# An SSD-and-experts kernel: ScalarE's Relu ahead of the decay exponentials, reordered queues, and a second sum bank for the last sequence

### Which function is being tuned?

```python
# attention part, per sequence (8 sequences of 512 tokens, width 128), h = rmsnorm(layernorm(x))
proj = h @ w_in_proj                       # z 256, x 256, B 512, C 512, dt 8
x = silu(causal_conv(x, 4 taps) + conv_b)
dt = softplus(dt_raw @ w_dt + b_dt); dt_h = mean of dt over each head's 32 columns
lcs = cumsum(dt_h * -exp(A_log))           # per chunk
M = exp(where(lower triangle, lcs_i - lcs_j, -inf))
y = (M * (C @ B.T)) @ x  +  exp(lcs) * C @ state;   state = exp(lcs_last) * state + (M_last * x).T @ B
x = x + residual + (rmsnorm((y + D * x) * silu(z)) @ w_out_proj)
# feed-forward part, f = layernorm(x), 2 shared and 4 routed experts of 128 -> 512 -> 128
weights = softmax(f @ gate_w + gate_b); top 2 of 4 are kept
shared = mean over 2 experts of relu(f @ sw1 + sb1) @ sw2 + sb2
routed = sum over kept experts of weight * (relu(f @ rw1 + rb1) @ rw2 + rb2)
out = x + shared + routed
```

### What was edited?

On ScalarE, `relu` of a slot now comes ahead of the half chunk of decay exponentials (`next_decays`), and ahead of two B copies and the copies of x tokens in slots 5 and 6. On the DMA queue, the `seg` transfer of chunk 2 is issued ahead of the broadcast of the gate weights (`wbc`). On TensorE, the cumulative sums (`lcs`) go from slot 7 to slot 8, and projections 12 and 13 change places. On VectorE, `norm2_apply` goes behind `act_low` in slot 1, the second convolution is done in slot 1 whole, and `dt_clamp` goes to slot 3. For the last sequence alone, sums alternate between MAIN[3] and FOUT (`sum_bank`), and the last addition is made on VectorE (`last_term`). A few steps of the opening change places.

```diff
--- before.py
+++ after.py
@@ -287,7 +287,9 @@
 
         def made(s, j):
 
-            return nth(s, 14, ((j + 2) % 4 if is_seq(s, 0) and j < 4 else j) + 1)
+            if is_seq(s, 0):
+                return nth(s, 14, ((j + 2) % 4 if j < 4 else j) + 1)
+            return nth(s, 14, (25 - j if j > 11 else j) + 1)
 
         def bodies(eng, opening, body):
 
@@ -300,6 +302,10 @@
             body(n_seq - 1, n_seq - 2, n_seq - 3)
             body(None, n_seq - 1, n_seq - 2)
             body(None, None, n_seq - 1)
+
+        def sum_bank(s, b):
+
+            return MAIN[3] if is_seq(s, n_seq - 1) and (b < 8 or b // 4 in (3, 5)) else FOUT
 
         def block_at(i, prev, older):
 
@@ -372,6 +378,10 @@
                 if s is not None and not is_seq(s, n_seq - 1):
                     sp_eng.wait_ge(xr_ready, nth(s, 4, 4))
                     sp_eng.dma_start(x_in[:], x_dram[s + 1]).then_inc(x_loaded, 16)
+                if s is not None:
+                    sp_eng.wait_ge(mg_ready, nth(s, 8, 2))
+                    sp_eng.wait_ge(xw_ready, nth(s, 6, 2))
+                    segments(s, 2)
                 if prev is not None:
                     if (v := nth(prev, 4, 0)) is not None:
                         sp_eng.wait_ge(term_ready, v)
@@ -380,10 +390,9 @@
                                      gk_dram.rearrange("(c q) t -> c q t", c=NCH)[:, 0:NE, :].rearrange("c e t -> c (e t)").partition_broadcast(P))\
                         .then_inc(wbc_in, 16)
                 if s is not None:
-                    for c in (2, 3):
-                        sp_eng.wait_ge(mg_ready, nth(s, 8, 2 * c - 2))
-                        sp_eng.wait_ge(xw_ready, nth(s, 6, 2 * c - 2))
-                        segments(s, c)
+                    sp_eng.wait_ge(mg_ready, nth(s, 8, 4))
+                    sp_eng.wait_ge(xw_ready, nth(s, 6, 4))
+                    segments(s, 3)
                     sp_eng.wait_ge(cte_ready, nth(s, 3, 1))
                     sp_eng.wait_ge(state_step, nth(s, 8, 3))
                     growth_rows(s, 3)
@@ -579,7 +588,7 @@
 
             def g_transposes(s, prev):
                 if s is not None:
-                    pe.wait_ge(c2_ready, nth(s, 3, 2))
+                    pe.wait_ge(c2_ready, nth(s, 3, 3))
                 pe.wait_ge(gate_kept, nth(prev, 1, 1))
                 for c in range(NCH):
                     ins = mm(MAIN[2][32 * c:32 * c + 32, 0:P], kept[:, c * NE:c * NE + 32], ident[:], start=True, stop=True)
@@ -599,20 +608,24 @@
                 g, k = divmod(b, NF)
                 begins = b in (0, 8, 12, 16, 20)
                 ends = b in (7, 11, 15, 19, 23)
-                if b == 0:
+                last = is_seq(prev, n_seq - 1)
+                if b == 0 and last:
+                    pe.wait_ge(mg_ready, nth(prev, 8, 8))
+                if b == (8 if last else 0):
                     if (v := nth(prev, 4, 0)) is not None:
                         pe.wait_ge(term_ready, v)
-                if b == 8:
+                if b == (12 if last else 8):
                     pe.wait_ge(shared_ready, nth(prev, 1, 1))
-                if b in (12, 16, 20):
-                    pe.wait_ge(term_ready, nth(prev, 4, b // 4 - 2))
+                if b in ((16, 20) if last else (12, 16, 20)):
+                    pe.wait_ge(term_ready, nth(prev, 4, b // 4 - (3 if last else 2)))
+                dst = sum_bank(prev, b)
                 r = b % RING
                 pe.wait_ge(act_l_ready, nth(prev, NBLK, b + 1))
                 if is_seq(prev, 0) and b == 0:
                     pe.wait_ge(w2l_set, NG)
-                mm(FOUT[:], w2h[:, g, k, :], act_l[:, r, :], start=begins, stop=False)
-                mm(FOUT[:], w2l[:, g, k, :], act_h[:, r, :], start=False, stop=False)
-                mm(FOUT[:], w2h[:, g, k, :], act_h[:, r, :], start=False, stop=ends).then_inc(second_done, 1)
+                mm(dst[:], w2h[:, g, k, :], act_l[:, r, :], start=begins, stop=False)
+                mm(dst[:], w2l[:, g, k, :], act_h[:, r, :], start=False, stop=False)
+                mm(dst[:], w2h[:, g, k, :], act_h[:, r, :], start=False, stop=ends).then_inc(second_done, 1)
 
             def fold_gate():
 
@@ -664,9 +677,11 @@
                 if i == 7:
                     proj(s, 10)
                     proj(s, 11)
+                if i == 8:
                     lcs(s)
-                if i in (8, 9):
-                    proj(s, i + 4)
+                    proj(s, 13)
+                if i == 9:
+                    proj(s, 12)
                 if i >= CHUNKS_FROM:
                     c, step = divmod(i - CHUNKS_FROM, 3)
                     if step == 0 and c < NCH - 1:
@@ -738,10 +753,10 @@
                 proj(0, 8)
                 proj(0, 9)
                 lcs(0)
+                proj(0, 10)
+                proj(0, 11)
                 x_tokens(0, 0)
                 x_tokens(0, 1)
-                proj(0, 10)
-                proj(0, 11)
                 proj(0, 12)
                 proj(0, 13)
                 for c in range(NCH):
@@ -844,7 +859,7 @@
                 act.wait_ge(second_done, nth(prev, NBLK, 8))
                 if (v := nth(prev, 1, 0)) is not None:
                     act.wait_ge(outT_psum, v)
-                nc.scalar.activation(acc, FOUT[:], ACT.Identity, bias=b2sum[:], scale=0.5).then_inc(shared_ready, 1)
+                nc.scalar.activation(acc, sum_bank(prev, 0)[:], ACT.Identity, bias=b2sum[:], scale=0.5).then_inc(shared_ready, 1)
 
             def decays(s, c, hf):
                 if hf == 0:
@@ -880,15 +895,13 @@
                 if i == 4:
                     b_copy(s, 0)
                     b_copy(s, 1)
-                if i in (5, 6):
-                    b_copy(s, i - 3)
-                    xs_copy(s, i - 5)
-                if i in (7, 8, 9):
-                    c_copy(s, i - 6)
                 if i == 7:
+                    c_copy(s, 1)
+                if i == 8:
                     chunk_decays(s)
-                if i in (10, 11):
-                    decays(s, 0, i - 10)
+                    c_copy(s, 3)
+                if i == 9:
+                    c_copy(s, 2)
                 if i >= CHUNKS_FROM:
                     c, step = divmod(i - CHUNKS_FROM, 3)
                     if step == 0 and c < NCH - 1:
@@ -902,10 +915,13 @@
                             growth(s, c + 1)
                         if c == NCH - 1 and not is_seq(s, n_seq - 1):
                             x_copy(s + 1, 0)
-                    if step > 0 and c < NCH - 1:
-                        decays(s, c + 1, step - 1)
                     if step == 2 and c == NCH - 2 and not is_seq(s, n_seq - 1):
                         hT(s + 1)
+
+            def next_decays(s, i):
+                c, step = divmod(i - CHUNKS_FROM + 3, 3)
+                if step > 0 and c < NCH:
+                    decays(s, c, step - 1)
 
             def body(s, prev, older):
                 for i in range(NBLK):
@@ -917,6 +933,11 @@
                         keep_x1(prev, older)
                     if new := block_at(i, prev, older):
                         relu(*new)
+                    if s is not None and i in (5, 6):
+                        b_copy(s, i - 3)
+                        xs_copy(s, i - 5)
+                    if s is not None and i >= CHUNKS_FROM - 2:
+                        next_decays(s, i)
                     if s is not None and i == 4:
                         nc.scalar.preload_act_table_set("natural_log_exp_and_others")
                         softplus(s)
@@ -971,10 +992,10 @@
                 b_copy(0, 1)
                 silu_x(0, 0)
                 chunk_decays(0)
+                b_copy(0, 2)
+                b_copy(0, 3)
                 silu_x(0, 1)
                 nc.scalar.preload_act_table_set("natural_log_exp_and_others")
-                b_copy(0, 2)
-                b_copy(0, 3)
                 for b in (1, 2, 3):
                     c_copy(0, b)
                 decays(0, 0, 0)
@@ -982,6 +1003,7 @@
                 for i in range(CHUNKS_FROM, NBLK):
                     c, step = divmod(i - CHUNKS_FROM, 3)
                     scan_part(0, i)
+                    next_decays(0, i)
                     if step == 1 and c < NCH - 1:
                         w2_high(2 * c)
                         w2_high(2 * c + 1)
@@ -1224,8 +1246,12 @@
                 dve.wait_ge(wbc_in, nth(prev, 16, 16))
                 if (v := nth(prev, 4, e)) is not None:
                     dve.wait_ge(acc_ready, v)
-                v_.scalar_tensor_tensor(term.rearrange("p (c t) -> p c t", c=NCH), FOUT[:].rearrange("p (c t) -> p c t", c=NCH),
+                v_.scalar_tensor_tensor(term.rearrange("p (c t) -> p c t", c=NCH), sum_bank(prev, 8 + 4 * e)[:].rearrange("p (c t) -> p c t", c=NCH),
                                         b2r[:, e:e + 1], wbc[:, :, e, :], ALU.add, ALU.mult).then_inc(term_ready, 1)
+
+            def last_term(prev):
```

(20 more changed lines are left out.)

### What does the profiler show before the change?

How to read it: one execution, slowest core, us unless ns; L and a number is a source line. 1 busy time by engine, 2 the same in 40 slices (tenths; PEclk the granted TensorE clock), 3 DMA queues, 4 the chain that set the end, 5 groups by cost and what they waited for, 6 DMA issues and landing times.

```text
span 625.4 us, 11773 instructions
## 1 busy us (share of the span) xinstructions
PE 568.7 (91%) x3976; PEld 445.0 (71%) x3976; DVE 448.1 (72%) x1049; ACT 351.4 (56%) x753; POOL 179.6 (29%) x233
## 2 busy tenths in 40 slices
PE   6798989998989999899998989899998989989995
PEld 5676867786767777677676767677677866768763
DVE  3879757876679866678679866787677766675653
ACT  3684467637664467527575377535676375742341
POOL 2067104421144214430145211532144202252011
PEclk9999889999999999899999999999998999999999
DMA  7531026100550007200350006400161005500120
GB/s 209 150 108 31 1 81 147 52 1 2 138 157 3 1 29 193 75 1 0 98 178 17 0 0 174 119 0 0 45 198 50 0 1 127 135 18 1 49 40 17
DMA packets 36919, 41.40 MB, mean 66 GB/s; under 512 B 3306, under 2 KB 27284, under 8 KB 36884
## 3 DMA queue, kind: packets, MB, share of 16 engines
q1 hardware_dynamic: 36240, 40.78, 23.3%
q10 hardware_dynamic: 644, 0.17, 0.2%
HBM read 37.79 MB, written 3.15 MB: 65 GB/s over the span
## 4 chain that ended last, share of the span: by engine, by line
PE 29%; DVE 20%; issue 18%; ACT 8%; POOL 6%; DMA 6%; SPq 1%; DVEq 0%; POOLq 0%; ACTq 0%
DMA seg<-lc_rows 5%; PE bank L405 4%; DVE act_l L1219 3%; PE bank L613 3%; PE bank L407 3%; PE bank L406 3%; ACT act_h L835 3%; PE bank L516 3%; PE bank L614 2%; PE bank L615 2%; POOL seg L1424 2%; PE bank L562 2%; ACT seg L855 2%; POOL CTe L1410 2%; PE bank L553 2%
## 5 line engine op out<-in xcount | busy, mean ns | idle before, releaser
L1219 DVE SCALAR_TENSOR_TENSOR act_l<-bank,act_h 128x512 fp32r<-128x512 f32 x192 | 132.0, 688 | 112.1 <-ACT act_h L835 110.2
L835 ACT ACTIVATE act_h<-bank 128x512 fp32r<-128x512 f32 x192 | 114.7, 597 | 83.5 <-PE bank L407 79.8
L1433 POOL TENSOR_TENSOR late<-late 128x512 f32<-128x512 f32 x32 | 46.4, 1451 | 251.1 <-DVE late L1227 251.1
L613 PE MATMUL bank<-act_l,w2h 128*128 128x512 f32 x192 | 79.6, 415 | 23.4 <-DVE late L1227 21.7
L405 PE MATMUL bank<-fTl,w1h 128*128 128x512 f32 x192 | 88.6, 462 | 8.9 <-DVE act_l L1219 6.3
L855 ACT ACTIVATE seg<-seg,lneg 128x128 f32<-128x128 f32 x256 | 81.3, 391 | 26.1 <-DMA seg<-lc_rows 26.1
L407 PE MATMUL bank<-fTh,w1h 128*128 128x512 f32 x192 | 76.2, 397 | 0.0
L406 PE MATMUL bank<-fTh,w1l 128*128 128x512 f32 x192 | 76.1, 397 | 0.0
L614 PE MATMUL bank<-act_h,w2l 128*128 128x512 f32 x192 | 75.9, 395 | 0.0
L615 PE MATMUL bank<-act_h,w2h 128*128 128x512 f32 x192 | 75.9, 395 | 0.0
L613 PEld LDWEIGHTS bank<-act_l,w2h 128*128 128x128 f32 x192 | 36.4, 190 | 41.5 <-DVE late L1227 28.6
(11 more groups left out here) (172 smaller groups left out, 1085.0 us busy)
## 6 DMA issues: line engine op xcount, KB each, us to landing
seg<-lc_rows SPq DMA_DIRECT2D x32, 512.0 KB, 4.7
late<-gk_rows SPq DMA_DIRECT2D x8, 1024.0 KB, 8.5
grow<-lc_rows SPq DMA_DIRECT2D x48, 128.0 KB, 5.2
x_in<-L_attn_hidden_dram SPq DMA_DIRECT2D x8, 256.0 KB, 2.9
out_dram<-late SPq DMA_DIRECT2D x8, 256.0 KB, 2.5
late<-L_ffn_sw_dram SPq DMA_DIRECT2D x2, 512.0 KB, 6.1
late<-L_ffn_rw_dram SPq DMA_DIRECT2D x1, 1024.0 KB, 6.3
CT<-L_attn_w_in_proj_dram SPq DMA_DIRECT2D x1, 772.0 KB, 6.9
```

Of the source, the lines that this page charges most:

```text
L613: mm(FOUT[:], w2h[:, g, k, :], act_l[:, r, :], start=begins, stop=False)
L835: nc.scalar.activation(act_h[:, b % RING, :], HID[b % 2][:], ACT.Relu).then_inc(act_h_ready, 1)
L1219: v_.scalar_tensor_tensor(act_l[:, r, :], HID[b % 2][:], 0.0, f(act_h[:, r, :]), ALU.max, ALU.subtract)\
L1433: g.tensor_tensor(acc, acc, term, ALU.add).then_inc(acc_ready, 1)
```

### How long did it take before?

| what | value |
|---|---|
| time, median of 3 runs | 631.07 us (629.84 to 632.64) |
| profiled execution | 627.16 us, span 625.4 us |
| TensorE busy (matmuls) | 568.7 us, 91% |
| VectorE, ScalarE, GpSimd busy | 448.1 us, 351.4 us, 179.6 us |
| TensorE busy from 220 to 290 us | 64.36 us, granted clock 0.98 |
| TensorE busy from 600 to 626 us | 16.98 us, granted clock 0.94 |
| VectorE `routed_out` (L1227) | 32 times, 742 ns each |
| GpSimd `late<-late` sum (L1433) | 32 times, 1451 ns each |

### Did it help?

The kernel now needs 5.4% less time.

The kernel after took 594.47 us (median of 4 runs, 593.74 to 597.96) against 630.46 us before (4 runs, 627.43 to 632.64): a ratio of 0.9459, 95% interval 0.9403 to 0.9515: 36.0 us less by the medians, 34.1 us by the ratio. The profiled execution took 597.96 us with a span of 596.2 us, 29.2 us under the span before.

The account below looks back on a forecast made before the run. The prediction took TensorE to bound the kernel, 568.7 of 625.4 us being matmuls. Its terms, 10.5 + 3 + 2.5 + 2 - 5 = 13 us off 631, gave 618 us, with a range of 609 to 628 us.

Parts of the forecast that it names:

- Where TensorE's wait grows: A new expert's first matmul waits for VectorE's read, 21.7 us in 16 waits; in chunk slots it grows from ScalarE's queue.
- The size of that term: Wait for VectorE's read of the old sum: 1.5 of about 3 us less in each of seven bodies, 10.5 us.
- first term of the sum: The 10.5 us gain from TensorE's shorter wait for VectorE to read the old sum, over seven bodies.
- The lower clock, 3 us: Matmuls behind the long gap run at a lower clock, 0.98 granted from 220 to 290 us; 3 us gain.
- The cumulative sums, 2.5 us: Moving the cumulative sums on TensorE frees most of a 3.7 us wait, say 2.5 us.
- The loss of 5 us through later masks: Later cumulative sums delay chunk 0's masks; its scores may hold up TensorE about 0.7 us in seven bodies, 5 us lost.
- The last sequence, 2 us: Two waits of 0.71 us vanish and a 1.26 us GpSimd addition becomes one on VectorE, together 2 us.
- The strongest way to the other side: Gate broadcast lands late, later masks hold up every chunk's scores, 0.8 us for 28 chunks: 636 us; slower by over 0.5%: 0.06.

### Why the direction was right and the size was wrong

**The main cause.** ScalarE's Relu of a hidden block stood behind other work in ScalarE's queue at the two places of a body where VectorE must read a finished expert sum before TensorE may reuse the single sum bank: in slots 5 to 6 behind a B copy and the copy of x tokens, in slots 16 to 18 behind decay exponentials whose rows had not landed. TensorE's wait for those reads was 21.7 us in 16 waits: 13.0 us in seven waits at slot 18, 6.6 us in six at slot 6, and 2.1 us in three in the last sequence. The change makes it 2.3 us in all, and the kernel goes from 630.46 to 594.47 us.

The two places were told apart by runs on the kernel before. With the Relu ahead of the exponentials alone it took 611.22 us (against 628.04), with chunk 2's decay rows ahead of the gate broadcast alone 613.32 us (against 628.04), with both 610.02 us (against 630.32): two cures of one wait, each nearly sufficient. With the copies of slots 5 and 6 behind the Relu too, it took 600.21 us (against 630.32), 10 us less again. With only one of the two cures taken out of the kernel after, it took 598.75 us (exponentials first) or 597.59 us (broadcast first).

That ScalarE works its queue in order is what all of this rests on. The traces show it: before the change the Relu in slot 16 started only at 254.33 us, behind exponentials that had waited 3.57 us for their rows. VectorE had idled 3.51 us for that Relu, and read the old sum at 258.67 us, with TensorE waiting. The Trainium skill says so in "TensorE: Matmul & The Clock Gate", section "Architectural detail: the array is 16× 32×32, not 1× 128×128" (ScalarE and VectorE are strict first-in, first-out), and the trace agrees.

```profile
254.33 0.58 ACT L835 ACTIVATE act_h<-bank 128x512 fp32r<-128x512 f32 x1
...
254.94 0.69 DVE L1219 SCALAR_TENSOR_TENSOR act_l<-bank,act_h 128x512 fp32r<-128x512 f32 x1 [3.51 <-ACT act_h L835]
...
258.67 0.74 DVE L1227 SCALAR_TENSOR_TENSOR late<-bank,cols,late 128x512 f32<-128x512 f32 x1
```

**Where TensorE's wait grows, and that it is the thing to win.** The prediction said that the largest wait is for VectorE's read of the old sum and that in the chunk slots it grows out of ScalarE's queue. Right, and the runs show it.

**The size of that term: wrong, and the step that failed.** The prediction took away 1.5 of about 3 us in each of seven bodies, 10.5 us, because "FOUT is still single, so part of the wait stays", with 0.71 us in the last sequence as its measure. In the bodies the wait fell by 17.3 us, from 19.6 to 2.3. Next to nothing stays: 0.24 us at slot 18 and about 0.16 us at slot 6. The 0.71 us were read from a stretch without attention work. With the Relu, the decay rows and the copies moved but the sum bank still single everywhere (600.21 us), the three waits of the last sequence stayed at 0.70 to 0.71 us while those of the full bodies were 0.24 us or less. In a full body TensorE has transposes, projections or state products between the last block of a sum and the next, and by the order of the rows these cover the 0.74 us read. The bound came from the wrong stage.

**The second place: missed.** The prediction counted 16 waits but followed only the one behind the exponentials; its "about 3 us" a body is both places taken together. It did not weigh that the diff also moves the Relu ahead of the copies in slots 5 and 6. That part, added to the two others, gave 10 us: nearly as much as the whole first term of the sum. This is the wait at slot 6 before the change:

```profile
226.01 0.50 PE L613 MATMUL bank<-act_l,w2h 128*128 128x512 f32 x1 [1.14 <-DVE late L1227]
```

**A wait not counted.** TensorE's `first` waited 6.3 us in 12 waits for VectorE to free a hidden bank, and 0.7 us after. With the exponentials ahead of the Relu again in the kernel after it was 5.4 us, so the order of the Relu is needed. It is not enough: on the kernel before, the Relu ahead of the exponentials alone left 3.8 us, six waits of about 0.5 us early in a body and one of 0.7 us in the last sequence. The six went only in kernels with VectorE's new order of slots 0 to 3 as well; no run takes that order alone.

**The lower clock, 3 us: not seen, and not settled.** The prediction tied the half-rate stretch behind the 2.82 us gap to that gap. The gaps are gone, but half-rate stretches are still there, elsewhere, and the mean granted clock of the profiled executions is 0.975 after and 0.981 before. Much of that difference lies in the first 80 us (0.91 against 0.96), ahead of the first wait at slot 18 (114.97 us). The mean also varies from one execution of a kernel to the next (0.966 to 0.981 in 14 of the kernel before, 0.972 to 0.985 in six of the kernel after), so a term of 3 us can be neither claimed nor excluded.

**The cumulative sums, 2.5 us: more than balanced by a new wait.** Their wait of 3.7 us went to nothing, but TensorE now waits 5.7 us in 7 waits for `dt_add`, the sum of the `dt` projection and its bias, which VectorE does behind the convolution that is whole in slot 1. That the convolution is what delays it is read from VectorE's order; no run separates these moves.

**The loss of 5 us through later masks: did not come.** TensorE's wait for the masked scores is 2.1 us before and 2.5 us after, so the later cumulative sums were absorbed ahead of the scores; ScalarE's wait for decay rows even fell, from 26.1 to 1.8 us.

**The last sequence, 2 us: about right.** From TensorE's first product of slot 18 in the last body with attention work to the end the profiled executions took 76.6 us before and 74.9 us after. With the Relu, the decay rows and the copies moved, but not the last sequence's banks, it was 77.0 us; in the two kernels after with one cure put back, 75.0 and 73.6 us. The three waits of 0.7 us are gone in all kernels with the second bank. No run does that part alone, and the difference between the ratio of the kernel with three moves (0.9508, 0.9435 to 0.9580) and that of the full change (0.9459, 0.9403 to 0.9515) lies inside the intervals: what the remaining parts are worth together is not settled by the times.

**The strongest way to the other side: did not happen.** The gate broadcast was feared to be issued over 2 us later and to land after VectorE wants it. It is issued at 237.03 us, 0.41 us behind the decay rows, and lands 9.0 us later (median of 8), about 246.0 us, and VectorE reads at 247.41: in time by an estimated 1.4 us.

**The sum.** The prediction came to 13 us, and the kernel gained 36.0 us by the medians. The largest parts that it left out are the rest of the wait for the read (17.3 against 10.5 us), the loss that did not come (5 us), and the wait of `first` (5.6 us).

### What carries over to other kernels?

Give the instruction that TensorE's next reuse of a bank hangs on the front of its slot on every engine, and put work that is wanted a slot later, above all work that waits for a transfer, behind it; look at every slot with such a reuse, since two copies of 0.6 us ahead of the Relu cost 10 us here, where the late decay rows cost 15 to 17. When a remaining wait is estimated, read it from the stage that it will stand in, not from a tail where the waiting engine has nothing else to do. Two cures of one wait are not to be added: one of them alone gave 15 to 17 us, both gave 20. When two kernels' tails are compared, start both at the same piece of work: a piece that the change itself moved is no mark.

### What did the runs show of the hardware?

TensorE's clock fell to the lower of its two levels (1.2 and 2.4 GHz) in stretches where its records leave no idle time. The profile's windows: us, us, busy time of TensorE, its weight loads, VectorE, ScalarE and GpSimd (instructions), granted clock, DMA share, GB/s. Before, behind waits of 2.82, 1.79 and 1.80 us:

```profile
259.47:264.47 5.00, 5.00 (x25) 3.87 (x26) 4.40 (x8) 2.65 (x8) 4.98 (x8) 0.66 0.00 0
404.50:409.50 5.00, 5.00 (x48) 4.24 (x50) 4.10 (x9) 2.35 (x8) 4.18 (x9) 0.68 0.00 0
475.00:480.00 5.00, 4.47 (x23) 3.40 (x24) 4.60 (x8) 1.80 (x5) 4.44 (x6) 0.66 0.04 13
```

After, at the end of three of the bodies:

```profile
197.00:202.00 5.00, 5.00 (x28) 4.83 (x28) 0.91 (x5) 0.05 (x1) 2.24 (x2) 0.66 0.00 0
332.00:337.00 5.00, 5.00 (x31) 4.87 (x31) 1.92 (x4) 0.00 (x0) 2.24 (x2) 0.72 0.00 0
470.00:475.00 5.00, 5.00 (x28) 4.89 (x28) 1.02 (x4) 0.00 (x0) 2.24 (x2) 0.66 0.00 0
```

And what stood there, with the one short wait ahead of it:

```profile
468.32 0.50 PE L626 MATMUL bank<-act_l,w2h 128*128 128x512 f32 x1 [0.24 <-DVE act_l L1241]
...
469.12 1.94 PE L562 MATMUL bank<-ones,sq 128*128 128x1 f32 x16
470.92 3.56 PE L571 MATMUL bank<-w_out,yT 128*128 128x128 f32 x16
474.24 0.48 PE L414 MATMUL bank<-hTl,wh 128*128 128x512 f32 x1
```

A mean of 0.66 over 5 us is partly 1.2 and partly 2.4 GHz. TensorE had done 16 matmuls of one column (L562), 1.94 us, when the 16 of `out_projection` took 3.56 us. Of the seven bodies of the kernel after, four were slowed in this place (3.66, 3.59, 3.56 and 3.36 us) and three were not (2.03 us each), with the same matmuls of one column ahead. This is one of the three:

```profile
266.76 2.03 PE L571 MATMUL bank<-w_out,yT 128*128 128x128 f32 x16
```

So each of the four stretches costs an estimated 1.3 to 1.6 us (the difference to 2.03 us), they stand behind busy TensorE, not behind a gap of over 0.24 us, and the narrow matmuls alone do not bring them. Nor does a gap alone. Before, the waits of 2.82, 1.79 and 1.80 us at slot 18 were followed by a granted clock of 0.66 over 5 us, but those of 1.73, 1.66 and 2.23 us (at 186.40, 331.75 and 548.82 us) by 1.00.

The Trainium skill, "TensorE: Matmul & The Clock Gate", Part 1, says that the gate is set by how busy TensorE has been recently; the three low stretches of before stand behind waits of 1.79 us and more, which agrees with that. The wait of 2.23 us with a full clock behind it, and the stretches of after, where TensorE's rows show 5.00 us busy of 5.00, show that neither a gap nor a busy row alone tells which clock will be granted. What decides between them, no run here shows.
